# Tile rows of a two-layer expert network transposed on load by the DMA, and weight and activation splitting moved between engines

**Trace summary.** One profiled execution on the slowest core, in us unless ns is written; L12 is line 12 of the kernel. 1 busy time (PEld: TensorE's weight loads), 2 busy tenths in 40 slices (PEclk: granted clock), 3 DMA queues, 4 the chain that ended last, 5 costly groups with the idle time before them and its releaser, 6 DMA issues. The chain is left out here.

```text
span 897.1 us, 21959 instructions
## 1 busy us (share of the span) xinstructions
PE 713.6 (80%) x6136; PEld 613.7 (68%) x6137; DVE 512.3 (57%) x1175; ACT 500.6 (56%) x856; POOL 371.7 (41%) x445
## 2 busy tenths in 40 slices
PE   5567598966429999999999586069999999999951
PEld 4455487856328788888888455058888888888840
DVE  4899846656543888886444377527773333333318
ACT  6788614433328777786666032158766666666610
POOL 4455211543531778774222125528882222222210
PEclk9988899978659999999999755579999999999985
DMA  8766065344144243421110512543411111114026
GB/s 269 216 212 210 23 174 157 99 150 140 61 130 141 77 135 140 141 94 49 47 35 25 192 50 75 178 143 131 131 48 57 50 44 53 47 47 145 26 69 238
DMA packets 55288, 99.78 MB, mean 111 GB/s; under 512 B 9281, under 2 KB 35330, under 8 KB 52994
## 3 DMA queue, kind: packets, MB, share of 16 engines
q1 hardware_dynamic: 45522, 75.45, 26.6%
q0 software_dynamic: 7296, 19.97, 6.2%
q10 hardware_dynamic: 2416, 3.70, 1.4%
HBM read 71.78 MB, written 30.47 MB: 114 GB/s over the span
## 5 line engine op out<-in xcount | busy, mean ns | idle before, releaser
L1218 DVE TENSOR_TENSOR rows<-U 128x512 f16<-128x512 f32 x176 | 152.8, 877 | 213.2 <-ACT U L1050 213.2
L921 POOL DMA_INDIRECT ys<-yout,yid x88 | 102.6, 1166 | 242.4 <-DVE yout L1203 198.0
L1435 PE MATMUL Y<-R,U 128*128 x704 | 192.1, 273 | 11.1 <-DVE yout L1203 11.1
L1421 PE MATMUL Z<-xT,R 128*128 128x256 f16 x704 | 193.9, 275 | 6.5 <-ACT xT L1025 2.5
L1422 PE MATMUL Z<-xT,R 128*128 128x256 f16 x704 | 193.7, 275 | 0.0
L1423 PE MATMUL Z<-xT,R 128*128 128x256 f16 x704 | 193.6, 275 | 0.0
L1045 ACT ACTIVATE U<-Z,tprm 128x256 f32<-128x256 f32 x352 | 177.5, 555 | 27.7 <-DVE rows L1218 14.7
L1436 PE MATMUL Y<-R,U 128*128 x704 | 192.1, 273 | 0.0
L1437 PE MATMUL Y<-R,rows 128*128 x704 | 192.0, 273 | 0.0
L1025 ACT ACTIVATE xT<-PT 128x1024 f16<-128x1024 f16 x44 | 45.0, 1022 | 144.3 <-PE PT L1407 144.3
L1050 ACT ACTIVATE U<-U 128x512 f16<-128x512 f32 x176 | 110.8, 630 | 7.0
(11 more groups left out here) (228 smaller groups left out, 1121.1 us busy)
## 6 DMA issues: line engine op xcount, KB each, us to landing
stage<-in_L_ffn_W_dram SPq DMA_DIRECT2D x24, 1024.0 KB, 5.8
xtile<-arena SPq DMA_DIRECT2D x44, 257.0 KB, 2.8
stage<-in_adj_dram SPq DMA_DIRECT2D x8, 1024.0 KB, 6.3
U<-in_adj_dram SPq DMA_DIRECT2D x8, 1024.0 KB, 5.9
R<-ys SPq DMA_DIRECT2D x16, 512.0 KB, 7.0
yout<-in_x_dram SPq DMA_DIRECT2D x32, 128.0 KB
pad_rows<-zeros SPq DMA_DIRECT2D x8, 256.0 KB, 5.2
x_dram<-yout SPq DMA_DIRECT2D x16, 128.0 KB, 2.5
```

Of the source, the lines that this page charges most:

```text
L921: pool.indirect_dma_start(ys[l], bass.IndirectOffsetOnAxis(ap=yid[:, h, i:i + 1], axis=0), yout[:, h, i, :], None).then_inc(y_sent[h], 16)
L1218: dve.tensor_tensor(hid_lo[:, h, 2 * q:2 * q + 2, :], hid[:, 2 * q:2 * q + 2, :], hid_hi[:, h, 2 * q:2 * q + 2, :], ALU.subtract).then_inc ...
L1421: pe.matmul(Z[:, c, :], hi, xT[:, h, k, :], start=(k == 0), stop=False)
L1435: pe.matmul(Y[:, i, :], hid_hi[:, h, c, block], hi, start=(c == 0), stop=False)
```

**Timings so far.**

| What | Value |
|---|---|
| time, median of 3 runs | 900.63 us (899.59 to 902.92) |
| time of the profiled execution | 899.14 us |
| its span | 897.1 us |
| PE busy | 713.6 us, 80% of the span |
| VectorE, ScalarE, GpSimd busy | 512.3, 500.6, 371.7 us |
| PE busy in 310 to 440 us (first level) | 123.18 of 130 us |
| PE busy in 700 to 800 us (second level) | 99.34 of 100 us, granted clock 1.00 |

**Reference program.**

```python
def moe_level(x, Wr, W1, b1, W2, b2, k):            # k = 2
    probs = softmax(x @ Wr)
    dispatch = one_hot(top_k(probs, k)).sum(-2)
    xm = x[:, None, :] * dispatch[..., None]
    h = relu(einsum('sed,edf->sef', xm, W1) + b1)
    y = einsum('sef,efd->sed', h, W2) + b2
    return sum(y * probs[..., None], axis=1)

a_norm = dis[:, None] * adj * dis[None, :]           # dis = (adj.sum(1) + EPS) ** -0.5
x = x + (a_norm @ layernorm(x)) @ W.T + b
x = x + moe_level(moe_level(layernorm(x), Wr0, ...), Wr1, ...)
```

**Patch.** The tile rows go from DRAM straight into `xT` by a transposing DMA, so that TensorE's transposes, ScalarE's copy and `xtile` are gone; the ids come by a small DMA of their own. A tile load now waits for the first layer of the tile two before it. The weight load of a step is issued ahead of its tile load. The high part of the weights goes from GpSimd to ScalarE, after the third quarter of a tile, and two of the four roundings to `hid_hi` go from ScalarE to VectorE.

```diff
         def tile_load(sp, l, t, h):
             n = T0[l] + t
...
+                sp.wait_ge(logits_made, (l + 1) * NB)
+                sp.wait_ge(xr_made, (l + 1) * NB)
-            if some(n - 1):
-                sp.wait_ge(tile_transposed, n - 1)
             if some(3 * (n - 1)):
                 sp.nop(nofuse=True)
                 sp.wait_ge(tile_params, 3 * (n - 1))
-            sp.dma_start(xtile[:, h, :, :], arena[l][at(src, TP), :].rearrange("(p s) w -> p s w", s=S)).then_inc(tile_loaded[h], 16)
+            if some(4 * (n - 1)):
+                sp.nop(nofuse=True)
+                sp.wait_ge(z_made, 4 * (n - 1))
+            with nc.allow_non_contiguous_dma(reason="one id of each row"):
+                sp.dma_start(xid[:, h, :].bitcast(F16).rearrange("p (s a) -> p s a", a=2), arena[l][at(src, TP), IDC:IDC + 2].rearrange("(s p) w -> p s w", s=S)).then_inc(ids_loaded[h], 16)
+            sp.dma_start_transpose(xT[:, h, :, :], arena[l][at(src, TP), 0:2 * D]).then_inc(tile_loaded[h], 16)
...
                 def step(t, h, turn):                                   # SyncE
+                    if turn:
+                        w_load(sp, *turn_tiles(turn[0]), ms=(turn[1],))
                     if not (isinstance(t, int) and t in (0, TILES[l] - 1)):
                         tile_load(sp, l, t + 1, 1 - h)
-                    if turn:
-                        w_load(sp, *turn_tiles(turn[0]), ms=(turn[1],))
...
-                    if turn:                                            # GpSimd
-                        w_high_pool(pool, *turn_tiles(turn[0]), turn[1])
...
-                    if not (isinstance(t, int) and t == TILES[l] - 1):  # ScalarE
-                        tile_copy(l, t + 1, 1 - h)
...
-                        act.wait_ge(hid_made, n * FC + 2 * q + 2)
-                        act.activation(hid_hi[:, h, 2 * q:2 * q + 2, :], hid[:, 2 * q:2 * q + 2, :], ACT.Copy).then_inc(hid_hi_made, 1)
+                        if q % 2 == 0:
+                            act.wait_ge(hid_made, n * FC + 2 * q + 2)
+                            act.activation(hid_hi[:, h, 2 * q:2 * q + 2, :], hid[:, 2 * q:2 * q + 2, :], ACT.Copy).then_inc(hid_hi_made, 1)
                         if turn and q == 0:
                             w_square(act, *turn_tiles(turn[0]), ms=(turn[1],))
+                        if turn and q == 2:
+                            w_high(act, *turn_tiles(turn[0]), ms=(turn[1],))
...
-                        dve.wait_ge(hid_hi_made, 4 * n + q + 1)         # VectorE
+                        if q % 2 == 0:
+                            dve.wait_ge(hid_hi_made, 2 * n + q // 2 + 1)
+                        else:
+                            dve.wait_ge(hid_made, n * FC + 2 * q + 2)
+                            dve.nop(nofuse=True)
+                            dve.tensor_copy(hid_hi[:, h, 2 * q:2 * q + 2, :], hid[:, 2 * q:2 * q + 2, :]).then_inc(hid_hi_rounded, 1)
+                            dve.wait_ge(hid_hi_rounded, 2 * n + q // 2 + 1)
...
-            def tile_transpose(l, t, h):                                # TensorE
-                n = T0[l] + t
-                pe.wait_ge(tile_loaded[h], ring(n, h))
-                if some(n):
-                    pe.wait_ge(tile_copied, n)
-                for a in range(2 * KD):
-                    for i in range(S):
-                        ins = pe.transpose(PT[:, a, i, :], xtile[:, h, i, a * P:(a + 1) * P], ident16[:, :])
-                ins.then_inc(tile_transposed, 1)
...
-                    pe.wait_ge(tile_copied, n + 1)
+                    pe.wait_ge(tile_loaded[h], ring(n, h))
                     for q in range(5):
                         if q < 4:
                             layer1(n, h, q, w)
-                        if q == 0 and not (isinstance(t, int) and t == TILES[l] - 1):
-                            tile_transpose(l, t + 1, 1 - h)
```

More of the change, by code:

```diff
@@ L96, in bass_gnn_moe @@
         xin, xn = yout[:, 0, :, :], yout[:, 1, :, :]
-        xtile = sb("xtile", [P, 2, S, RW], F16)
+        xid = sb("xid", [P, 2, S], I32)
         xb = xT[:, 1, :, :].rearrange("p a t -> p (a t)").bitcast(F32).rearrange("p (b d) -> p b d", b=2)
@@ L248, in bass_gnn_moe @@
         params_made = sem("params_made")
-        tile_transposed = sem("tile_transposed")
-        tile_copied = sem("tile_copied")
         tile_params = sem("tile_params")
@@ L255, in bass_gnn_moe @@
         hid_hi_made = sem("hid_hi_made")
+        hid_hi_rounded = sem("hid_hi_rounded")
         hid_lo_made = sem("hid_lo_made")
@@ L273, in bass_gnn_moe @@
         tile_loaded = [sem(f"tile_loaded{h}") for h in range(2)]
+        ids_loaded = [sem(f"ids_loaded{h}") for h in range(2)]
         y_sent = [sem(f"y_sent{h}") for h in range(2)]
@@ L366, in w_high @@
                 act.activation(hi, src, ACT.Copy, scale=wscl[:, m, at(n, 1)]).then_inc(w_hi, 1)
[L368 to L374, removed]
         def w_low(dve, n, l, e, s, ms=BOTH):
@@ L715, in in_blocks, with in_tiles @@
                 step(r, r % 4)
-        def in_tiles(eng, l, step, written_out=False):
+        def in_tiles(eng, l, step):
             NT = TILES[l]
@@ L724, in in_tiles @@
             turns = (first + 1, EM) if l else (0, EARLY)
[L725 to L732, removed]
+            with eng.Fori(*turns) as j:
+                for o in range(2):
+                    step(j * 2 + (o + 2 - 2 * turns[0]), o, (j, o))
             with eng.Fori(1 + turns[1] - turns[0], NT // 2 - 1) as i:
@@ L902, in keep @@
                 e = pool.value_load(tab[0:1, 2, at(t, 1)], min_val=0, max_val=EXPERTS[l] - 1)
-                pool.wait_ge(tile_loaded[h], ring(n, h))
+                pool.wait_ge(ids_loaded[h], ring(n, h))
                 if some(FC * (n - 1)):
@@ L907, in keep @@
                 pool.tensor_copy(tgam[:, at(t, 1)], prm[l][:, at(e, 1), 1:2].rearrange("p a c -> p (a c)")).then_inc(tile_params, 1)
-                pool.tensor_copy(tids[:, at(t, 1), :].rearrange("p a s -> p (a s)").unsqueeze(2), xtile[:, h, :, IDC:IDC + 2].bitcast(I32)).then_inc(tile_params, 1)
+                pool.tensor_copy(tids[:, at(t, 1), :].rearrange("p a s -> p (a s)").unsqueeze(2), xid[:, h, :].unsqueeze(2)).then_inc(tile_params, 1)
             def scatter_results(l, t, h):
@@ L931, in step @@
                 def step(t, h, turn):
-                    if l == 1 and not (isinstance(t, int) and (t < 2 or t >= TILES[1] - 2)):
+                    if l == 1 and not isinstance(t, int):
                         pool.wait_ge(params_made, 2 + turn[0] - EARLY if turn else 2 + EM - EARLY) if h or not turn else None
@@ L936, in step @@
                         keep(l, t + 1, 1 - h)
-                    if turn:
-                        w_high_pool(pool, *turn_tiles(turn[0]), turn[1])
                     if not (isinstance(t, int) and t == 0):
                         scatter_results(l, t - 1, 1 - h)
-                in_tiles(pool, l, step, written_out=True)
+                in_tiles(pool, l, step)
                 scatter_results(l, TILES[l] - 1, (TILES[l] - 1) % 2)
@@ L1018, in _ @@
             w_high(act, *turn_gnn(NG - 1))
-            def tile_copy(l, t, h):
-                n = T0[l] + t
[L1022 to L1025, removed]
-            def tiles(l):
[L1028 to L1033, removed]
+            def tiles(l):
+                act.wait_ge(v_lo, NB)
                 def step(t, h, turn):
                     n = T0[l] + t
-                    if not (isinstance(t, int) and t == TILES[l] - 1):
-                        tile_copy(l, t + 1, 1 - h)
                     act.wait_ge(tile_params, 3 * n + 3)
@@ L1398, in _ @@
             count(0)
-            def tile_transpose(l, t, h):
-                n = T0[l] + t
-                pe.wait_ge(tile_loaded[h], ring(n, h))
-                if some(n):
-                    pe.wait_ge(tile_copied, n)
-                for a in range(2 * KD):
-                    for i in range(S):
-                        ins = pe.transpose(PT[:, a, i, :], xtile[:, h, i, a * P:(a + 1) * P], ident16[:, :])
-                ins.then_inc(tile_transposed, 1)
             def weights(t):
@@ L1449, in tiles @@
                     pe.wait_ge(xr_made, 2 * NB)
-                tile_transpose(l, 0, 0)
                 def step(t, h, turn):
```

**Outcome.** Faster: a run takes 1.6% less time than it did.

| | before | after |
|---|---|---|
| median | 900.11 us (899.01 to 902.92) | 885.43 us (884.74 to 888.55) |
| ratio of the times, 95% interval | | 0.9837 (0.9822 to 0.9852) |
| profiled execution, its span | 899.14, 897.1 us | 888.55, 886.7 us |

The change is 14.7 us faster, 1.6%; the forecast was 27 us. The execution that was profiled after the change is the longest of its four, so the two spans differ by only 10.4 us.

What follows compares the result with a forecast made beforehand. TensorE was taken to set the pace in both tile stages, with turns bound by GpSimd's high part: 900.6 - 20 (transposes) - 7 (turns), about 873 us, range 855 to 903.

Steps and rivals of the forecast that it cites:

- the second step: In the 16 turns: with the high part on ScalarE, a turn falls to TensorE's 10.6 us or slightly above, about 7 us.
- The transposes: On TensorE, in each of 44 tiles: 0.45 us removed, about 20 us, all of it on the path.
- ScalarE's load: In turns: ScalarE, giving up the tile's copy and two roundings, keeps under TensorE's pace, though with little left.
- about 13 us of room: Transposing load may start some 13 us ahead of its use, so may take about four times as long without harm.
- the way to slower: In 16 turns: a 12 us transposing load behind a weight load lands some 5 us late, 2.5 us each: about 913 us.
- The first tile of a level: At each level's start: transposes and copy leave the path and a slower load comes onto it, put at zero.

**Why the forecast of a gain held, and why only half of it came.**

The forecast was faster by 27 us, to 873 us: 20 us from the 8 transposes of each of 44 tiles, which would leave TensorE's path, and 7 us from 16 turns (tiles beside which half of an expert's weights is prepared), which would fall to TensorE's pace once the high part of the weights was made on ScalarE instead of GpSimd. Measured: 885.4 us against 900.1, 14.7 us faster. The direction and the range of 855 to 903 held; the second step failed, and with it a part of the first.

**The transposes.** Where TensorE sets the pace, the step held: tiles without turns fell from 10.91 to 10.52 us in the first level and from 11.05 to 10.65 in the second, 0.4 us each where 0.45 was forecast. But this was counted for all 44 tiles, and in the 16 turns TensorE doesn't set the pace, so that most of what it saves there turns into waiting. Over some 28 tiles it is 11 us instead of 20. With the transposing load and the order of loads alone, the rest of the kernel as before, it took 883.4 us: all of the measured gain comes from this part. Turns fell by 0.24 us in the first level and not at all in the second in that run.

**The turns, the step that failed.** They were forecast at 10.6 us and took 11.97 us in the first level (12.12 before) and 11.69 us in the second (11.72 before). GpSimd's pass did hold them before, as the forecast said, in two ways. In the first level it held VectorE's subtraction, which took 3.64 us beside the pass and 0.69 us otherwise; in the kernel after the change none takes more than 0.78 us. In the second level VectorE's low part of the weights waited for the pass itself, up to 4.71 us. The Trainium skill, GPSIMD Engine Reference, Specifications, says that GpSimd shares its SBUF interfaces with VectorE and that VectorE's instructions with two SBUF inputs contend there; this subtraction reads two, and the trace agrees with 3.64 against 0.69 us.

The forecast then compared ScalarE's total work with TensorE's pace, and left out where the high part stands in ScalarE's queue. It stands ahead of the ReLUs of a tile's fourth quarter, and it needs a scale that VectorE makes late. So ScalarE waits 2.2 us for VectorE and then works 2.0 us on the high part, while VectorE waits 2.5 us for the ReLUs behind it; then VectorE goes on with roundings, results and low part, up to the next scale. This circle takes 11.9 us in the first level, though neither engine is full: from 320 to 404 us VectorE is busy for 58.9 and ScalarE for 62.9 of 84 us. It is the main cause of the missing gain, and one edit shows it: with the high part behind the fourth quarter's ReLUs, everything else as in the change, turns took 10.76 and 10.65 us and the kernel 868.9 us, 0.968 of the time before (0.965 to 0.970) and below the forecast's 873. One reason that it came out below is that the forecast also took a turn before the change for too short: it read 11.55 us from one pair in the second level, where the means are 12.12 us in the first level and 11.72 in the second. By an estimate from these means 16 turns then give 20 us instead of the forecast's 14 with their transposes, and 28 other tiles 11, together 31 us where 30 were measured against the kernel before run beside it. With only the moves between engines, and the transposes left on TensorE, it took 898.5 us, a ratio of 1.000 (0.9986 to 1.0015) to the kernel before as it ran beside it: these moves took one obstacle from the turns and put another of the same size into them.

**ScalarE's load.** The forecast feared that ScalarE would be nearly full, and took the two roundings that left it, of the second and the fourth quarter of a tile, for a relief. With both back on ScalarE, the kernel took 882.2 us and the turns 11.49 us. On VectorE both roundings lie in the circle, 0.55 and 0.43 us; on ScalarE only the fourth quarter's does, 0.63 us, as ScalarE waits for the scale after the second quarter's anyway.

**The transposing load.** The forecast gave it about 13 us of room, and the way to slower was a load of 12 us. It landed in 3.2 us where nothing else was loading and in 4.1 us (median) beside weight loads, against 2.6 and 4.6 us for the plain load before. TensorE waited for it at the first tile of each level alone, 40.9 us in two waits, where it waited 38.1 us for the plain load and then still had the transposes and the copy ahead of it. The Trainium skill, Advanced Engine Details and Errata, X-Bar Transpose (TRN2), calls such transfers as fast as ordinary ones; undisturbed, this one took 0.6 us longer than the plain load, so the trace agrees only roughly.

**Between the levels.** The first tile of a level was put at zero. In the profiled execution 2.5 us were lost from the last result of the first level to the first of the second (117.1 us against 114.6). The three kernels with the high part on ScalarE ahead of the ReLUs took 116.4 to 118.3 us there, the ones with it elsewhere 113.5 to 114.6 us, which fits the same circle in the second level's first turns; this was not tried by itself. What the order of weight loads and tile loads is worth alone was not tried either.

**What to carry to other kernels.**

Price a pass that moves to another engine by its place in that engine's queue, not by the engine's busy time: an instruction that waits for a late value holds up all that lies behind it, and if the maker of that value needs something from there, the two engines run in a circle that no busy share shows. Read the period of each kind of step apart, and count what one engine saves only in steps where it sets the pace. Where a step stays slow though its slowest instruction went, look for two engines that each wait for the other within one step, and put the waiting instruction behind the work that others wait for.

**What was not expected of the hardware.**

GpSimd's pass over 128 x 2048 values didn't slow VectorE's subtraction in proportion; it seems to have held it up to a fixed point. In the ten turns of the first level, in the kernel before, the subtraction began 0.76 to 0.96 us into the pass and took 3.62 to 3.81 us, the less the later it began. It always ended 4.57 or 4.58 us after the pass began. That is 1.2 us before the end of the pass as recorded (5.75 us); with the usual 0.69 us for its own work, the subtraction got going about 1.9 us before that end. One that began 0.37 us into the pass, in the second level, took 0.68 us and was not held at all. Spans on GpSimd are rough in this profile, so it isn't shown whether the pass lets VectorE through before its end or is recorded as ending too late. The results pass right behind the subtraction, which reads PSUM, took its usual 0.86 us though GpSimd's pass was recorded as still under way.
